# Causal masks added by products of the scores' own tile shape from a strip of shifted identities, and all layer norms applied on ScalarE

## The chip, the cores and the metric

The kernel runs on 8 cores of one Trainium2 chip. Each core takes 4 of the 32 samples and needs nothing from the others. The metric is the device time, in microseconds, of the slowest core.

## The reference

One decoder layer with the layer norm behind each of its three parts. x is 32 x 256 x 256, the context is 32 x 120 x 256, all in float32.

```python
def _layernorm(x, axis=-1, eps=1e-05):
    m = jnp.mean(x, axis=axis, keepdims=True)
    v = jnp.var(x, axis=axis, keepdims=True)
    return (x - m) / jnp.sqrt(v + eps)
...
# causal self-attention, 16 heads of 16, scores through a rank of 32
    q_lr = jnp.einsum('bhtd,hdr->bhtr', q, Wq_lsr)
    k_lr = jnp.einsum('bhtd,hdr->bhtr', k, Wk_lsr)
    scores = jnp.einsum('bhir,bhjr->bhij', q_lr, k_lr) * scale
    causal_mask = jnp.triu(jnp.ones((Tq, Tq), dtype=bool), k=1)
    scores = jnp.where(causal_mask, jnp.float32(-jnp.inf), scores)
    attn = jax.nn.softmax(scores, axis=-1)
    y = jnp.einsum('bhij,bhjd->bhid', attn, v)
    return y @ Wo.T + bo
...
# attention to the context: softmax(q k^T), a mask on its columns, and a projection over the tokens
# the third part, on x and on x moved by one token
    r = jax.nn.sigmoid(jnp.einsum('btc,dc->btd', xr, W_r))
    k = jnp.einsum('btc,dc->btd', xk, W_k)
    out = r * jnp.einsum('btc,dc->btd', jnp.square(jax.nn.relu(k)), W_v)
...
    x = _layernorm(x + attention(x))
    x = _layernorm(x + cross_attention(x, ctx_1024))
    x = _layernorm(x + third_part(x))
```

## The kernel before

Each core works on its 4 samples (n = 0 to 3) in a software pipeline: every engine walks through a fixed list of steps, such as `S2.3` (step, sample, part), and semaphores tie the lists together. The self-attention scores of a sample are made in 6 chunks of 128 x 1024, twice: `S` (queries by keys, from which VectorE takes the row maxima) and `T` (keys by queries with the shift in, from which ScalarE takes the exponentials). Each head's product has a stationary operand of 63 or 64 rows by 128 columns out of `stack`, in the upper or the lower half of the rows in turn; the operands come into the three `stack` buffers by DMA, after these were cleared (`blank0` to `blank2`). Behind the scores of a chunk `causal_mask` adds -1e30 to the two 64 x 64 triangles on the diagonal by four products in bfloat16. The two `ps_wide` tiles of a chunk are freed by VectorE (`max`) or ScalarE (`exp`). A layer norm is statistics on VectorE, a power of -0.5 on GpSimd (`dev`), and the application: on VectorE for the first two norms of a sample (`norm` in the list of VectorE), on ScalarE for the third, after VectorE made the bias -mean * rstd (`move`).

Of the kernel before, what the change touches and what calls it, by code (L numbers as in the profile page):

```python
# [7 lines left out]
BF16 = mybir.dt.bfloat16  # L8
I32 = mybir.dt.int32
ALU = mybir.AluOpType  # L10
# [3 lines left out]
P = 128  # L14
# [11 lines left out]
EDGE = 64  # L26
# [5 lines left out]


SP_ORDER = """
    wq0 lsr0 square0 x0 wk0 cols0 wv0 x1 wx0 small0 x2 spread0.2 spread0 spread0.4 spread0.5 spread0.3 spread0.1
    ctx2 ctx1 spread1 spread1.2 x3 spread1.5 spread1.1 spread1.4 spread1.3 wo0 res0 ctx0 wxv0 shift0 spread2.1
    spread2.5 spread2.2 spread2.3 spread2 spread2.4 ctx3 spread3.5 res1 shift1 spread3.2 res2 spread3.3 res3
    spread3.1 wf0 spread3 spread3.4 shift2 shift3 store0 store0.1 store1 store1.1 store2 store2.1 store3 store3.1
"""
PE_ORDER = """  # L40
    lsr0 fold0 bias0 q0 k0 wx0 v0 q1 k1 v1 S0.2 S0 k2 S0.4 S0.3 q2 S0.1 S0.5 k3 S1.2 S1 S1.4 S1.3 c0 T0.2 T0 S1.1
    T0.3 kx0 S1.5 T0.4 PV0 T0.1 T0.5 q3 S2.2 S2 PV0.1 S2.3 v2 S2.4 T1.2 v3 T1 S2.1 vx0 S2.5 z0 T1.3 T1.4 PV1 T1.5
    T1.1 kx1 S3.2 S3 PV1.1 T2.2 xt0 T2 S3.3 kx2 S3.4 sc0 S3.1 S3.5 z1 T2.3 T2.4 PV2 T2.1 T2.5 vx1 g0 PV2.1 T3.2 xt1
    zz0 T3 sc1 z2 kx3 T3.3 vx2 PV3 T3.4 g1 T3.1 zz1 T3.5 xt2 PV3.1 xx0 vx3 sc2 z3 kf0 g2 rf0 zz2 xt3 xx1 sc3 vf0 xx2
    g3 kf1 zz3 rf1 kf2 vf1 xx3 rf2 vf2 kf3 rf3 vf3
"""
ACT_ORDER = """
    xhi0 qhi0 xhi1 khi0 qhi1 xhi2 vpad0 khi1 xhi3 khi2 vpad1 qhi2 exp0.2 exp0 exp0.3 khi3 exp0.4 exp0.1 exp0.5 kxc0
    qhi3 exp1.2 exp1 vpad2 vpad3 exp1.3 exp1.4 vxc0 exp1.5 exp1.1 exp2.2 kxc1 exp2 xtc0 kxc2 aexp0 exp2.3 exp2.4
    anrm0 exp2.1 exp2.5 vxc1 gc0 xtc1 exp3 exp3.2 aexp1 exp3.3 anrm1 kxc3 vxc2 gc1 exp3.4 exp3.1 exp3.5 xtc2 xxc0  # L50
    aexp2 vxc3 anrm2 gc2 relu0 sq0 tanh0 xtc3 xxc1 aexp3 anrm3 xxc2 gc3 relu1 sq1 relu2 tanh1 xxc3 sq2 tanh2 relu3
    sq3 tanh3 norm0.2 norm1.2 norm2.2 norm3.2
"""
DVE_ORDER = """
    blank1 blank0 lsrc0 folded0 biasc0 weight0.1 weight0.2 qlo0 klo0 bvrep0 blank2 wxc0 qlo1 max0.2 max0 klo1 max0.4
    max0.3 max0.1 max0.5 turn0 max1.2 max1 max1.4 max1.3 klo2 qlo2 cc0 max1.1 max1.5 klo3 turn1 out0 max2.2 max2
    max2.3 qlo3 max2.4 out0.1 max2.1 max2.5 turn2 res0 out1 norm0 max3.2 max3 out1.1 max3.3 max3.4 smax0 max3.1
    max3.5 srec0 turn3 res1 out2 norm1 out2.1 ress0 smax1 res2 srec1 norm0.1 norm2 out3 ress1 out3.1 smax2 mixk0
    mixr0 srec2 res3 norm1.1 norm3 ress2 smax3 norm2.1 srec3 gate0 mixk1 mixr1 mixk2 ress3 mixr2 norm3.1 stat0 gate1
    mixk3 mixr3 gate2 stat1 stat2 gate3 move0.2 move1.2 stat3 move2.2 move3.2  # L60
"""
POOL_ORDER = """
    zero0 rows1 xlo0 rows0 xlo1 consts0 xlo2 xlo3 zrow0 rows2 resc0 dev0 resc1 dev1 resc2 dev0.1 dev2 half0 delta0
    resc3 dev1.1 dev3 dev2.1 delta1 delta2 sum0 dev3.1 delta3 sum1 sum2 dev0.2 dev1.2 sum3 dev2.2 dev3.2
"""
NARROW = (0, 1)
CHUNKS = 6
# [2 lines left out]
def steps_of(order):  # L70

    steps = []
    for word in order.split():
        place, _, part = word.partition(".")
        stage = place.rstrip("0123456789")
        steps.append((stage, int(place[len(stage):]), int(part or 0)))
    return steps
# [26 lines left out]
def decoder_layer(nc, x, x_turned, ctx_turned, mask_in, weights, lsr_turned, columns, rows_in, squares, edges, out):  # L104
# [7 lines left out]
    with es:  # L112
        def sb(name, shape, dt=F32):
            return es.enter_context(nc.sbuf_tensor(name, shape, dt))
# [4 lines left out]
        def sem(name):  # L119
            return es.enter_context(nc.semaphore(name))  # L120
# [4 lines left out]
        def ring(name, number, shape, dt=F32):  # L125
            return [sb(f"{name}{r}", shape, dt) for r in range(number)]
# [4 lines left out]

        square = sb("square", [P, 2, P])
        ident, same_head = square[:, 0, :], square[:, 1, :]
        identb = sb("identb", [P, P], BF16)
        mask_s = sb("mask_s", [P, 4, EDGE], BF16)
        mask_t = sb("mask_t", [P, 4, EDGE], BF16)
        ones_row = sb("ones_row", [1, P])
# [26 lines left out]
        p = sb("p", [P, CHUNKS, 1024])  # L164
# [23 lines left out]
        x2 = ring("x2", B, [P, NT, C])  # L188
# [56 lines left out]
        consts_ready = sem("consts_ready")  # L245
# [122 lines left out]
        def _(pe):  # L368
# [144 lines left out]

            def causal_mask(c, target, mask, first):

                for quarter in range(2):
                    for half in range(2):
                        r = slice(64 * half, 64 * half + 64)
                        o = target[64 * quarter:64 * quarter + 64, half * 512:(half + 1) * 512]
                        n, at_b = (4, EDGE * quarter) if c in NARROW else (2, first + EDGE * quarter)  # L520
                        o = o.rearrange("p (n w) -> p n w", n=n)[:, :, at_b:at_b + EDGE]
                        last = nc.tensor.matmul(o, identb[r, 64 * half:64 * half + 64], mask[r, 0:n, :],  # L522
                                                start=False, stop=True, skip_group_check=True)
                return last

            def S(n, c):
                target = wide_free("S", n, c)
                for s in range(2):
                    pe.wait_ge(parts_spread[s], 16 * 3 * (n + 1))
                if n < RING:  # L530
                    pe.wait_ge(rows_loaded[n], 16 * 2)
                if n == 0:
                    pe.wait_ge(consts_ready, 1)
                chunk_scores(n, c, target, 0)
                causal_mask(c, target, mask_s, P).then_inc(s_filled, 1)

            def T_(n, c):
                target = wide_free("T", n, c)
                pe.wait_ge(shift_loaded[n % TAIL], turn_of(n, TAIL) * 16 * (P // BLOCK))
                chunk_scores(n, c, target, 1)  # L540
                causal_mask(c, target, mask_t, 0).then_inc(t_filled, 1)
# [490 lines left out]
        @block.gpsimd  # L1032
        def _(pool):
            def consts(n, part):
                done = [0]

                def link(ins):

                    done[0] += 1
                    ins.then_inc(consts_step, 1)  # L1040
                    pool.wait_ge(consts_step, done[0])

                for t, value in ((ones_row, 1.0), (neg_half, -0.5)):
                    link(nc.gpsimd.memset(t[:], value))
                link(nc.gpsimd.memset(mask_s[:], 0.0))
                link(nc.gpsimd.memset(mask_t[:], 0.0))
                for half in range(2):
                    r = slice(64 * half, 64 * half + 64)
                    for m, sign in ((mask_s, 1), (mask_t, -1)):
                        link(nc.gpsimd.affine_select(out=m[r], in_=m[r], compare_op=ALU.is_ge, fill=MASKED, base=0,  # L1050
                                                     pattern=[[0, 4], [-sign, EDGE]], channel_multiplier=sign))
                pool.wait_ge(loaded["loaded_square"], 16)
                nc.gpsimd.tensor_copy(identb[:], ident).then_inc(consts_ready, 1)

            def dev(n, i):

                pool.wait_ge(var_done[i], n + 1)
                if n == 0:
                    pool.wait_ge(consts_ready, 1)
                nc.gpsimd.tensor_tensor(rstd[n][:, i], var[n][:, i], neg_half[:], ALU.pow).then_inc(rstd_done[i], 1)  # L1060

            stages = {"consts": consts, "dev": dev}
            for stage, n, part in steps_of(POOL_ORDER):
                if stage in LOADS:
                    LOADS[stage](pool, n)
                elif stage in EITHER:
                    EITHER[stage](pool, nc.gpsimd, n, part)
                else:
                    stages[stage](n, part)
# [82 lines left out]
```

## Time and profile before

| what | value |
| --- | --- |
| time, median of 3 runs | 155.82 us (152.09 to 155.82) |
| the profiled execution: its time | 152.42 us |
| the profiled execution: span of its slowest core | 150.6 us (8 cores: 147.2 to 150.6 us) |
| TensorE (PE) busy | 128.6 us, 85% of the span |
| VectorE (DVE) busy | 106.9 us, 71% |
| ScalarE (ACT) busy | 60.7 us, 40% |
| GpSimd (POOL) busy | 39.0 us, 26% |
| share of the chain that ended last | PE 71%, DVE 13%, DMA 4%, ACT 3% |
| of it the mask products (L522) | 6.0% |
| clears of `stack` (L687), VectorE | 3, 3472 ns each |
| a clear of 128 x 512 float32 on GpSimd (L697) | 524 ns |
| granted TensorE clock, mean of the slowest core | 0.958 |

The span goes from a core's first to its last instruction. Busy times of engines overlap; the chain of work that ended last is the one path through them that sets the end. In 40 slices of the span, TensorE's busy share was

```profile
PE   0337996999799999999999999999999989999700
...
PEclk9999999999995599999999999999999999999975
```

where each digit is a slice of 3.8 us in tenths, and PEclk the granted clock in tenths of full speed.

### The profile page before, as it was taken

The page shows a single profiled execution, that of the slowest core. Times are in us where ns is not written, and L with a number is a line of the kernel's source. Part 1 is how long each engine was busy: PE and PEld are TensorE (multiplying, and loading weights), DVE is VectorE, ACT ScalarE, POOL GpSimd, SP SyncE. Part 2 cuts the span into 40 slices and gives each one's busy share as a digit, 9 for nine tenths or more (in the row PEclk, how much of TensorE's full clock was granted, in tenths as well). Part 3 has the DMA queues.
Part 4 walks back from the last instruction along what each step waited for, and adds up shares of the span by engine and source line. Part 5 has one row for each costly group of instructions (what it writes and reads, how often), then busy time and mean ns, then how long its engine had stood idle before and what let it go on. Part 6 is the DMA issues. An engine that isn't in the chain of part 4 may idle for free.

```text
span 150.6 us, 3086 instructions; the slowest of 8 cores (147.2 to 150.6 us)
## 1 busy us (share of the span) xinstructions
PE 128.6 (85%) x1150; PEld 100.9 (67%) x1150; DVE 106.9 (71%) x221; ACT 60.7 (40%) x113; POOL 39.0 (26%) x62
## 2 busy tenths in 40 slices
PE   0337996999799999999999999999999989999700
PEld 0237996888457677876768776876678768887500
DVE  5757359597974548966887984776688689959530
ACT  3010326105054280255544283754643654251382
POOL 5360274170030000002200050133082046243460
PEclk9999999999995599999999999999999999999975
DMA  4793088839565045891000000000000000000044
GB/s 107 198 276 101 15 333 229 326 102 214 167 223 174 4 122 164 233 264 70 4 0 4 0 4 4 0 2 7 0 0 0 0 4 0 0 0 0 0 139 139
DMA packets 9087, 13.67 MB, mean 91 GB/s; under 512 B 1844, under 2 KB 3513, under 8 KB 9049
## 3 DMA queue, kind: packets, MB, share of 16 engines
q1 hardware_dynamic: 8881, 13.09, 28.3%
q0 software_dynamic: 192, 0.39, 1.0%
q8 instruction: 9, 0.15, 0.4%
q14 instruction: 5, 0.04, 0.1%
HBM read 6.07 MB, written 1.05 MB: 47 GB/s over the span
## 4 chain that ended last, share of the span: by engine, by line
PE 71%; DVE 13%; DMA 4%; ACT 3%; issue 3%; POOL 2%; SPq 1%; ACTq 0%; DVEq 0%
PE ps_wide L509 15%; PE ps_m L475 9%; PE ps_m L556 8%; PE ps_m L450 6%; PE ps_wide L522 6%; PE ps_m L467 5%; DVE stack L687 5%; PE ps_m L459 3%; PE ps_m L582 3%; PE ps_m L592 3%; DMA square<-in_squares 3%; PE ps_m L613 3%; PE ps_m L624 2%; DVE turned_in L1004 2%; PE ps_m L602 2%
## 5 line engine op out<-in xcount | busy, mean ns | idle before, releaser
L912 DVE TENSOR_REDUCE row_max<-ps_wide 128x4 fp32r<-128x1024 f32 (+1 forms) x24 | 28.5, 1220 | 11.6 <-PE ps_wide L522 11.5
L760 ACT ACTIVATE p<-ps_wide 128x1024 f32<-128x1024 f32 x24 | 23.7, 1023 | 30.7 <-PE ps_wide L522 30.6
L509 PE MATMUL ps_wide<-stack 63*128 63x128 f32 (+3 forms) x256 | 27.7, 316 | 1.3 <-DVE row_max L912 1.0
L509 PEld LDWEIGHTS ps_wide<-stack 63*128 63x128 f32 (+1 forms) x256 | 18.6, 193 | 9.2 <-issue 4.0
L1060 POOL TENSOR_TENSOR rstd<-var,neg_half 128x2 f32<-128x2 f32 x12 | 9.0, 750 | 61.1 <-DVE var L955 61.1
L475 PE MATMUL ps_m<-w_whole,turned_in 128*128 128x256 f32 x64 | 15.4, 384 | 0.0
L556 PE MATMUL ps_m<-p,v_pad 128*32 128x256 f32 (+1 forms) x256 | 13.3, 354 | 0.0
L475 PEld LDWEIGHTS ps_m<-w_whole,turned_in 128*128 128x128 f32 x64 | 11.7, 190 | 1.6
L687 DVE MEMSET stack<- 128x4096 f32 x3 | 10.4, 3472 | 3.3 <-PEq L1138 1.7
L556 PEld LDWEIGHTS ps_m<-p,v_pad 128*32 128x32 f32 x256 | 7.6, 116 | 4.7 <-issue 1.8
L932 DVE STREAM_TRANSPOSE yu<-ps_m 128x512 f32<-128x512 f32 x8 | 5.7, 715 | 5.6 <-PE ps_m L556 5.5
L664 POOL TENSOR_TENSOR xT_lo<-x_in,xT_hi 128x512 fp32r<-128x512 f32 x4 | 5.1, 1272 | 14.2 <-ACT xT_hi L717 14.2
L467 PE MATMUL ps_m<-turned_in,w_whole 128*128 128x256 f32 x32 | 7.7, 384 | 0.7 <-DVE turned_in L1004 0.7
L725 ACT ACTIVATE parts<-ps_m,bq_fold 128x256 fp32r<-128x256 f32 x8 | 3.4, 477 | 11.5 <-PE ps_m L450 11.5
L671 POOL TENSOR_TENSOR stream<-stream,c 128x512 f32<-128x512 f32 x4 | 5.1, 1269 | 11.2 <-DVE c L882 11.2
L475 PE MATMUL ps_m<-w_whole,mixed 128*128 128x256 f32 x32 | 7.6, 379 | 0.0
L678 POOL TENSOR_TENSOR mixed<-x2T 128x512 f32<-128x512 f32 x4 | 4.3, 1065 | 12.1 <-ACT x2T L801 12.1
L467 PEld LDWEIGHTS ps_m<-turned_in,w_whole 128*128 128x128 f32 x32 | 5.9, 190 | 2.2 <-issue 1.4
L947 DVE BATCH_NORM_STATS2 bn<-stream 128x6 f32<-128x256 f32 x16 | 6.0, 418 | 1.4 <-POOL stream L683 1.2
L475 PEld LDWEIGHTS ps_m<-w_whole,mixed 128*128 128x128 f32 x32 | 5.9, 190 | 0.8
L522 PE MATMUL ps_wide<-mask_t,identb 64*64 64x128 bf16 (+1 forms) x96 | 6.5, 261 | 0.0
L522 PE MATMUL ps_wide<-mask_s,identb 64*64 64x128 bf16 (+1 forms) x96 | 6.5, 261 | 0.0
(112 smaller groups left out, 256.1 us busy)
## 6 DMA issues: line engine op xcount, KB each, us to landing
stack<-parts SPq DMA_DIRECT2D x24, 256.0 KB, 2.9
x_in<-in_x_turned SPq DMA_DIRECT2D x4, 256.0 KB, 4.7
stream<-in_x SPq DMA_DIRECT2D x4, 256.0 KB, 3.3
out_x<-stream SPq DMA_DIRECT2D x8, 128.0 KB, 1.8
p<-in_weights SPq DMA_DIRECT2D x3, 256.0 KB, 6.2
w_whole<-in_weights SPq DMA_DIRECT2D x1, 768.0 KB, 7.2
p<-in_weights SPq DMA_DIRECT2D x1, 512.0 KB, 7.6
w_whole<-in_weights SPq DMA_DIRECT2D x1, 512.0 KB, 6.8
```

Source lines behind the costliest of these rows:

```text
L450: last = nc.tensor.matmul(bank[:, a * T:(a + 1) * T], ww, ss, start=(e == 0), stop=(e == len(terms) - 1))
L467: last = nc.tensor.matmul(bank[:, a * T:(a + 1) * T], wT[w][:, k, a * P:(a + 1) * P], src[:, k, :], start=(k == 0), stop=(k == KC - 1))
L475: last = nc.tensor.matmul(bank[:, j * C:(j + 1) * C], src[:, k, j * P:(j + 1) * P], wT[w][:, k, :], start=(k == 0), stop=(k == KC - 1))
L509: nc.tensor.matmul(target[:, at_h:at_h + width], stack[slot_of(n)][r0:r0 + rows_n, left, h // 2, rows_at:rows_at + P], stack[slot_of(n)][r ...
L522: last = nc.tensor.matmul(o, identb[r, 64 * half:64 * half + 64], mask[r, 0:n, :], start=False, stop=True, skip_group_check=True)
L556: last = nc.tensor.matmul(bank[VW * j:VW * (j + 1), at_g + T - width:at_g + T], v_pad[slot_of(n)][:, tile, h, :], p[:, c, at_h:at_h + widt ...
L687: ops.memset(stack[n][:].bitcast(F32), 0.0).then_inc(stack_cleared[n], 1)
L760: nc.scalar.activation(p[:, c, :], wide_of("T", n, c)[:], ACT.Exp).then_inc(exp_done[c], 1)
L912: nc.vector.tensor_reduce(at[:, :, j0:j0 + nj, tile], wide_of("S", n, c)[:].rearrange("p (g j w) -> p g j w", j=nj, g=2), AX_X, ALU.max, n ...
L932: nc.vector.transpose(turned, bank_of("PV", n, half)[:]).then_inc(yu_turned[half], 1)
L947: last = nc.vector.bn_stats(bn[n][:, i, j, :], src[:, j, :])
L1060: nc.gpsimd.tensor_tensor(rstd[n][:, i], var[n][:, i], neg_half[:], ALU.pow).then_inc(rstd_done[i], 1)
```

## The change

The mask products now have the tile shape of the scores: a stationary operand of 64 rows by 128 columns, cut from a strip `ident_wide` of 192 columns whose middle 64 hold an identity in each half of the rows and whose outer columns are zero. Each of them writes all 128 partitions of the output, adding zero to the half that it doesn't mask. GpSimd makes the strip in `consts`. The first and second norm of each sample are applied on ScalarE, as the third was, with a `move` on VectorE ahead of each. The clears `blank1` and `blank2` go from VectorE to GpSimd, `zero0` from GpSimd to VectorE, and the lists of all five engines are put in a new order.

```diff
@@ -32,36 +32,36 @@
 SP_ORDER = """
-    wq0 lsr0 square0 x0 wk0 cols0 wv0 x1 wx0 small0 x2 spread0.2 spread0 spread0.4 spread0.5 spread0.3 spread0.1
...
+    square0 lsr0 wq0 x0 wk0 cols0 ctx0 wx0 wv0 x1 small0 spread0.2 spread0 spread0.4 spread0.1 spread0.5 spread0.3
...
 """
 PE_ORDER = """
-    lsr0 fold0 bias0 q0 k0 wx0 v0 q1 k1 v1 S0.2 S0 k2 S0.4 S0.3 q2 S0.1 S0.5 k3 S1.2 S1 S1.4 S1.3 c0 T0.2 T0 S1.1
-    T0.3 kx0 S1.5 T0.4 PV0 T0.1 T0.5 q3 S2.2 S2 PV0.1 S2.3 v2 S2.4 T1.2 v3 T1 S2.1 vx0 S2.5 z0 T1.3 T1.4 PV1 T1.5
...
+    lsr0 fold0 bias0 q0 k0 wx0 q1 v0 k1 kx0 S0.2 S0 v1 S0.3 v2 S0.4 S0.1 S0.5 k2 S1.2 S1 q2 S1.3 S1.4 k3 T0.2 T0 vx0
+    S1.1 T0.3 c0 S1.5 T0.4 PV0 T0.1 T0.5 q3 S2.2 S2 S2.3 PV0.1 T1.2 T1 v3 S2.4 S2.1 z0 T1.3 T1.4 PV1 S2.5 T1.1 kx1
...
 """
 ACT_ORDER = """
-    xhi0 qhi0 xhi1 khi0 qhi1 xhi2 vpad0 khi1 xhi3 khi2 vpad1 qhi2 exp0.2 exp0 exp0.3 khi3 exp0.4 exp0.1 exp0.5 kxc0
-    qhi3 exp1.2 exp1 vpad2 vpad3 exp1.3 exp1.4 vxc0 exp1.5 exp1.1 exp2.2 kxc1 exp2 xtc0 kxc2 aexp0 exp2.3 exp2.4
-    anrm0 exp2.1 exp2.5 vxc1 gc0 xtc1 exp3 exp3.2 aexp1 exp3.3 anrm1 kxc3 vxc2 gc1 exp3.4 exp3.1 exp3.5 xtc2 xxc0
-    aexp2 vxc3 anrm2 gc2 relu0 sq0 tanh0 xtc3 xxc1 aexp3 anrm3 xxc2 gc3 relu1 sq1 relu2 tanh1 xxc3 sq2 tanh2 relu3
-    sq3 tanh3 norm0.2 norm1.2 norm2.2 norm3.2
+    xhi0 qhi0 khi0 xhi1 vpad0 qhi1 khi1 xhi2 kxc0 vpad1 xhi3 vpad2 khi2 qhi2 exp0.2 exp0 exp0.3 khi3 exp0.4 exp0.1
+    exp0.5 vxc0 qhi3 exp1.2 exp1 exp1.3 exp1.4 vpad3 exp1.1 norm0 kxc1 exp1.5 xtc0 exp2.2 vxc1 aexp0 anrm0 vxc2
+    exp2.3 exp2 gc0 exp2.4 norm1 exp2.1 exp2.5 xtc1 exp3.2 exp3 exp3.3 aexp1 anrm1 exp3.4 exp3.1 gc1 kxc2 exp3.5
+    norm2 norm0.1 xtc2 xxc0 aexp2 kxc3 anrm2 norm1.1 gc2 relu0 xxc1 norm3 sq0 xtc3 tanh0 vxc3 aexp3 anrm3 relu1 gc3
+    norm2.1 xxc2 sq1 tanh1 norm3.1 relu2 xxc3 sq2 tanh2 norm0.2 relu3 sq3 tanh3 norm1.2 norm2.2 norm3.2
 """
 DVE_ORDER = """
-    blank1 blank0 lsrc0 folded0 biasc0 weight0.1 weight0.2 qlo0 klo0 bvrep0 blank2 wxc0 qlo1 max0.2 max0 klo1 max0.4
-    max0.3 max0.1 max0.5 turn0 max1.2 max1 max1.4 max1.3 klo2 qlo2 cc0 max1.1 max1.5 klo3 turn1 out0 max2.2 max2
-    max2.3 qlo3 max2.4 out0.1 max2.1 max2.5 turn2 res0 out1 norm0 max3.2 max3 out1.1 max3.3 max3.4 smax0 max3.1
-    max3.5 srec0 turn3 res1 out2 norm1 out2.1 ress0 smax1 res2 srec1 norm0.1 norm2 out3 ress1 out3.1 smax2 mixk0
-    mixr0 srec2 res3 norm1.1 norm3 ress2 smax3 norm2.1 srec3 gate0 mixk1 mixr1 mixk2 ress3 mixr2 norm3.1 stat0 gate1
-    mixk3 mixr3 gate2 stat1 stat2 gate3 move0.2 move1.2 stat3 move2.2 move3.2
+    blank0 lsrc0 folded0 biasc0 weight0.1 qlo0 klo0 bvrep0 wxc0 weight0.2 zero0 qlo1 max0.2 max0 klo1 max0.3 max0.4
+    max0.1 max0.5 turn0 max1.2 max1 max1.3 max1.4 klo2 qlo2 max1.1 cc0 max1.5 klo3 turn1 out0 max2.2 max2 max2.3
+    out0.1 qlo3 max2.4 max2.1 res0 max2.5 move0 turn2 out1 max3.2 max3 smax0 max3.3 out1.1 max3.4 srec0 max3.1 res1
+    max3.5 turn3 move1 out2 ress0 out2.1 smax1 move0.1 srec1 res2 out3 move2 ress1 out3.1 smax2 mixk0 move1.1 srec2
+    res3 mixr0 move3 ress2 mixk1 smax3 mixr1 srec3 gate0 move2.1 stat0 ress3 mixk2 move3.1 gate1 mixr2 stat1 mixk3
+    move0.2 mixr3 gate2 move1.2 stat2 gate3 move2.2 stat3 move3.2
 """
 POOL_ORDER = """
-    zero0 rows1 xlo0 rows0 xlo1 consts0 xlo2 xlo3 zrow0 rows2 resc0 dev0 resc1 dev1 resc2 dev0.1 dev2 half0 delta0
-    resc3 dev1.1 dev3 dev2.1 delta1 delta2 sum0 dev3.1 delta3 sum1 sum2 dev0.2 dev1.2 sum3 dev2.2 dev3.2
+    blank1 rows1 xlo0 rows0 xlo1 consts0 xlo2 blank2 xlo3 rows2 zrow0 resc0 resc1 half0 dev0 dev1 resc2 dev0.1 dev2
+    delta0 dev1.1 resc3 dev3 delta1 dev2.1 sum0 delta2 dev3.1 dev0.2 sum1 delta3 dev1.2 sum2 dev2.2 sum3 dev3.2
 """
@@ -131,7 +131,7 @@
 
         square = sb("square", [P, 2, P])
         ident, same_head = square[:, 0, :], square[:, 1, :]
-        identb = sb("identb", [P, P], BF16)
+        ident_wide = sb("ident_wide", [P, 3, EDGE], BF16)
         mask_s = sb("mask_s", [P, 4, EDGE], BF16)
         mask_t = sb("mask_t", [P, 4, EDGE], BF16)
         ones_row = sb("ones_row", [1, P])
@@ -513,13 +513,14 @@
 
             def causal_mask(c, target, mask, first):
 
+                columns_of = ident_wide[:].rearrange("p a e -> p (a e)")
                 for quarter in range(2):
                     for half in range(2):
                         r = slice(64 * half, 64 * half + 64)
-                        o = target[64 * quarter:64 * quarter + 64, half * 512:(half + 1) * 512]
                         n, at_b = (4, EDGE * quarter) if c in NARROW else (2, first + EDGE * quarter)
-                        o = o.rearrange("p (n w) -> p n w", n=n)[:, :, at_b:at_b + EDGE]
-                        last = nc.tensor.matmul(o, identb[r, 64 * half:64 * half + 64], mask[r, 0:n, :],
+                        o = target[:, half * 512:(half + 1) * 512].rearrange("p (n w) -> p n w", n=n)[:, :, at_b:at_b + EDGE]
+                        at_i = EDGE * (1 - quarter)
+                        last = nc.tensor.matmul(o, columns_of[r, at_i:at_i + P], mask[r, 0:n, :],
                                                 start=False, stop=True, skip_group_check=True)
                 return last
 
@@ -1049,8 +1050,9 @@
                     for m, sign in ((mask_s, 1), (mask_t, -1)):
                         link(nc.gpsimd.affine_select(out=m[r], in_=m[r], compare_op=ALU.is_ge, fill=MASKED, base=0,
                                                      pattern=[[0, 4], [-sign, EDGE]], channel_multiplier=sign))
+                link(nc.gpsimd.memset(ident_wide[:], 0.0))
                 pool.wait_ge(loaded["loaded_square"], 16)
-                nc.gpsimd.tensor_copy(identb[:], ident).then_inc(consts_ready, 1)
+                nc.gpsimd.tensor_tensor(ident_wide[:, 1], ident[:, 0:EDGE], ident[:, EDGE:P], ALU.add).then_inc(consts_ready, 1)
 
             def dev(n, i):
 
```

## Rows read from the trace of the kernel before

**Rows 1.** Chain that ended last, first 28 us: start us, us, engine, tile, line.

```profile
5.93 3.47 DVE stack L687
...
21.93 3.47 DVE stack L687
```

**Rows 2.** The same chain: score products (L509) and mask products (L522).

```profile
40.20 0.18 PE ps_wide L522 x4
...
55.20 0.43 PE ps_wide L509 x4
...
63.77 0.23 PE ps_wide L522 x4
```

**Rows 3.** The same chain, tail: a second norm, and a third one.

```profile
120.61 0.70 POOL rstd L1060
121.33 0.82 DVE x L987
...
145.65 1.09 ACT stream L822 x2
```

More of the change, by code:

```diff
@@ L34 @@
 SP_ORDER = """
-    wq0 lsr0 square0 x0 wk0 cols0 wv0 x1 wx0 small0 x2 spread0.2 spread0 spread0.4 spread0.5 spread0.3 spread0.1
-    ctx2 ctx1 spread1 spread1.2 x3 spread1.5 spread1.1 spread1.4 spread1.3 wo0 res0 ctx0 wxv0 shift0 spread2.1
-    spread2.5 spread2.2 spread2.3 spread2 spread2.4 ctx3 spread3.5 res1 shift1 spread3.2 res2 spread3.3 res3
-    spread3.1 wf0 spread3 spread3.4 shift2 shift3 store0 store0.1 store1 store1.1 store2 store2.1 store3 store3.1
+    square0 lsr0 wq0 x0 wk0 cols0 ctx0 wx0 wv0 x1 small0 spread0.2 spread0 spread0.4 spread0.1 spread0.5 spread0.3
@@ L39 @@
+    x2 x3 spread1.2 spread1.4 spread1.5 spread1 spread1.1 spread1.3 wxv0 shift0 spread2.5 wo0 spread2.1 spread2
+    spread2.3 res0 spread2.2 ctx2 spread2.4 wf0 shift1 res1 spread3.1 spread3.3 ctx1 spread3.2 spread3 res2 res3
+    spread3.4 spread3.5 ctx3 shift2 shift3 store0 store0.1 store1 store1.1 store2 store2.1 store3 store3.1
 """
 PE_ORDER = """
-    lsr0 fold0 bias0 q0 k0 wx0 v0 q1 k1 v1 S0.2 S0 k2 S0.4 S0.3 q2 S0.1 S0.5 k3 S1.2 S1 S1.4 S1.3 c0 T0.2 T0 S1.1
-    T0.3 kx0 S1.5 T0.4 PV0 T0.1 T0.5 q3 S2.2 S2 PV0.1 S2.3 v2 S2.4 T1.2 v3 T1 S2.1 vx0 S2.5 z0 T1.3 T1.4 PV1 T1.5
@@ L43 @@
-    T1.1 kx1 S3.2 S3 PV1.1 T2.2 xt0 T2 S3.3 kx2 S3.4 sc0 S3.1 S3.5 z1 T2.3 T2.4 PV2 T2.1 T2.5 vx1 g0 PV2.1 T3.2 xt1
-    zz0 T3 sc1 z2 kx3 T3.3 vx2 PV3 T3.4 g1 T3.1 zz1 T3.5 xt2 PV3.1 xx0 vx3 sc2 z3 kf0 g2 rf0 zz2 xt3 xx1 sc3 vf0 xx2
-    g3 kf1 zz3 rf1 kf2 vf1 xx3 rf2 vf2 kf3 rf3 vf3
+    lsr0 fold0 bias0 q0 k0 wx0 q1 v0 k1 kx0 S0.2 S0 v1 S0.3 v2 S0.4 S0.1 S0.5 k2 S1.2 S1 q2 S1.3 S1.4 k3 T0.2 T0 vx0
+    S1.1 T0.3 c0 S1.5 T0.4 PV0 T0.1 T0.5 q3 S2.2 S2 S2.3 PV0.1 T1.2 T1 v3 S2.4 S2.1 z0 T1.3 T1.4 PV1 S2.5 T1.1 kx1
@@ L46 @@
+    T1.5 S3.2 xt0 vx1 S3 sc0 S3.3 PV1.1 T2.2 vx2 S3.4 S3.1 z1 T2.3 T2 g0 S3.5 T2.4 PV2 T2.1 T2.5 zz0 xt1 PV2.1 T3.2
+    T3 sc1 T3.3 T3.4 z2 PV3 T3.1 g1 kx2 T3.5 zz1 PV3.1 xt2 xx0 kx3 sc2 z3 kf0 g2 xx1 zz2 rf0 xt3 vx3 sc3 vf0 kf1 g3
+    zz3 xx2 rf1 vf1 kf2 xx3 rf2 vf2 kf3 rf3 vf3
 """
 ACT_ORDER = """
-    xhi0 qhi0 xhi1 khi0 qhi1 xhi2 vpad0 khi1 xhi3 khi2 vpad1 qhi2 exp0.2 exp0 exp0.3 khi3 exp0.4 exp0.1 exp0.5 kxc0
-    qhi3 exp1.2 exp1 vpad2 vpad3 exp1.3 exp1.4 vxc0 exp1.5 exp1.1 exp2.2 kxc1 exp2 xtc0 kxc2 aexp0 exp2.3 exp2.4
```

## The prediction

> From about 28 us to 111 us the chain of waits is almost all TensorE; ahead of that and behind it the other engines and the transfers set the pace. So the change can pay in three places.
>
> Front. Two clears of `stack` on VectorE lie on the chain, 3.47 us each: one ahead of the fold of the query weights, one ahead of the copy that frees a bank for v0 [rows 1]. Both find VectorE free after the change, as blank1 and blank2 go to GpSimd. Not all of 6.9 us comes back: the fold then waits for its weights, and TensorE was only about 40% idle around the second. I count 3.5 us.
>
> Masks. Four products take 0.18 us with 128 columns and 0.23 us with 256, so they overlap; score products of the 64 x 128 shape take 0.43 us for four of 256 columns, 107 ns each, one behind the other [rows 2]. With that shape the masks cost between half and all of the columns' time: 0.11 to 0.21 us in the 32 chunks with 128 columns, 0.21 to 0.43 us in the 16 with 256. That is from 2.6 us less to 4.2 us more. I take half a microsecond more.
>
> Norms. In the tail an application on VectorE took 0.82 us, the two on ScalarE 1.09 us and need a bias step ahead [rows 3]. One or two of them lie on the tail's chain: 0.8 us more. In the middle they are hidden, and VectorE, 71% busy, loses up to eight such applications, 6.6 us of work; I give 0.8 us for that.
>
> Sum: 3.5 - 0.5 - 0.8 + 0.8 = 3.0 us less than the 152.1 to 152.4 us of the lowest and the profiled run, 149.2 us.
>
> The strongest way to the other side: the mask products run one behind the other at full column time, 4.2 us more, and GpSimd's clears (eight times 0.52 us each) hold up the first x and eat half of the front's gain, which ends at about 154 us.
>
> I predict 149.2 us, between 145.5 and 153.5 us. Faster by over 2%: 0.48; within 2%: 0.43; slower by over 2%: 0.09.

## The result: 6.4% faster

The changed kernel takes 142.88 us, median of 4 runs (142.76 to 144.77); the kernel before took 154.95 us in the same comparison (152.09 to 155.82). Some executions run at a lower granted clock and are slower; the ratio is 0.936, with a 95% interval of 0.923 to 0.949, over the others alone, in which the kernel before took 152.1 and 154.1 us. Against the 152.1 to 152.4 us of its lowest and its profiled run 9 to 10 us are gone, where 3.0 were forecast. The profiled execution took 144.77 us, its slowest core a span of 142.9 us (cores 6 and 7 had a granted clock of 0.81 from 125 to 135 us; the other six ended at 140.3 to 141.0 us).

The head of its page:

```profile
span 142.9 us, 3095 instructions; the slowest of 8 cores (140.3 to 142.9 us)
PE 123.8 (87%) x1150; PEld 99.7 (70%) x1150; DVE 95.9 (67%) x217; ACT 68.4 (48%) x129; POOL 45.4 (32%) x59
PE   0659869989999989999999999999899989999700
PEclk9999999999999999999999999999999999888875
PE 79%; DVE 6%; DMA 4%; issue 3%; POOL 2%; SPq 1%; ACT 1%; POOLq 1%; ACTq 0%
```

VectorE lost 11 us of work and ScalarE got 8 us more, as the change moves it. TensorE's busy time went from 128.6 to 123.8 us with the same 1150 products. And the two slices at half clock in the middle of the row PEclk are gone.

The chain that ended last (start us, us, what), front and end, to be read against [rows 1] and [rows 3]. L411 makes the folded bias, L450 the first q and k, L509 scores:

```profile
3.04 6.33 DMA cols<-in_columns
9.41 1.02 PE ps_m L411 x4
10.42 5.20 PE ps_m L450 x24
...
24.78 0.43 PE ps_wide L509 x4
...
139.08 0.17 DVE moved L980
139.28 0.60 ACT stream L823
```

No clear of `stack` is on the chain any more; ahead of the first q product stands the load of `cols` now. The first score product starts at 24.8 us, where it started at 27.7 us on the core shown before.

TensorE alone, in order of time (start us, us, line, out<-in): two chunks and what follows them, first before, then after. What counts is the distance from start to start, since the ends are modelled and overlap.

```profile
60.25 0.50 PE L509 MATMUL ps_wide<-stack 63*128 63x256 f32 x4
60.69 0.25 PE L522 MATMUL ps_wide<-mask_s,identb 64*64 64x128 bf16 x4
60.87 0.50 PE L509 MATMUL ps_wide<-stack 64*128 64x256 f32 x4
61.30 0.25 PE L522 MATMUL ps_wide<-mask_t,identb 64*64 64x128 bf16 x4
61.48 0.39 PE L459 MATMUL ps_m<-hi_Wv,xT_hi 128*128 128x256 f32 x1
```

```profile
62.40 0.50 PE L509 MATMUL ps_wide<-stack 63*128 63x256 f32 x4
62.74 0.29 PE L523 MATMUL ps_wide<-mask_s,ident_wide 64*128 64x128 bf16 x4
62.84 0.64 PE L509 MATMUL ps_wide<-stack 64*128 64x128 f32 x8
63.33 0.39 PE L523 MATMUL ps_wide<-mask_t,ident_wide 64*128 64x256 bf16 x4
63.65 1.15 PE L583 MATMUL ps_m<-ctxT,wx_fold 128*128 128x120 f32 x8
```

And a chunk of 128-column scores ahead of another one, before (core 2):

```profile
60.25 0.66 PE L509 MATMUL ps_wide<-stack 64*128 64x128 f32 x8
60.84 0.30 PE L522 MATMUL ps_wide<-mask_t,identb 64*64 64x256 bf16 x4
61.07 0.66 PE L509 MATMUL ps_wide<-stack 63*128 63x128 f32 x8
```

Before, four score products and four mask products took 0.62 us (60.25 to 60.87), whatever came next (60.87 to 61.48 ahead of other work). After, they take 0.44 us (62.40 to 62.84) when the next piece of work is another chunk: 0.34 us until the masks can start instead of 0.44, and 0.10 us from the masks to the next scores instead of 0.18. The masks' own columns have not become fewer; each of them now even fills twice as many columns of the array. What is gone is a wait at each change between the 64 x 128 and the 64 x 64 shape. When work of a third shape follows, the last wait stays, and only the one ahead of the masks is saved: 0.32 us from the 256-column masks to `kx`, the keys of the context (63.33 to 63.65), where the masks of the old shape took 0.24 us.

### The profile page after: what moved, and what is told of

The parts are those of the page before. It is cut to its first block, busy times and chain, and to the rows that moved or that the text cites. A ratio compares the mean times of both kernels' runs of the same rounds, so it can differ in the third digit from the quotient of the medians.

```text
span 142.9 us, 3095 instructions; the slowest of 8 cores (140.3 to 142.9 us)
## 1 busy us (share of the span) xinstructions
PE 123.8 (87%) x1150; PEld 99.7 (70%) x1150; DVE 95.9 (67%) x217; ACT 68.4 (48%) x129; POOL 45.4 (32%) x59
## 4 chain that ended last, share of the span: by engine, by line
PE 79%; DVE 6%; DMA 4%; issue 3%; POOL 2%; SPq 1%; ACT 1%; POOLq 1%; ACTq 0%
PE ps_m L475 15%; PE ps_wide L509 14%; PE ps_m L450 10%; PE ps_m L557 8%; PE ps_wide L523 5%; PE ps_m L459 5%; DMA cols<-in_columns 4%; PE ps_m L467 4%; PE ps_m L625 3%; PE ps_m L603 3%; PE ps_m L614 3%; PE ps_m L593 3%; PE ps_m L583 3%; PE ps_m L438 3%; DVE row_max L913 2%
## 5 line engine op out<-in xcount | busy, mean ns | idle before, releaser
L761 ACT ACTIVATE p<-ps_wide 128x1024 f32<-128x1024 f32 x24 | 23.8, 1021 | 22.9 <-PE ps_wide L523 22.9
L509 PE MATMUL ps_wide<-stack 63*128 63x128 f32 (+3 forms) x256 | 25.2, 304 | 1.3 <-DVE row_max L913 1.3
L509 PEld LDWEIGHTS ps_wide<-stack 63*128 63x128 f32 (+1 forms) x256 | 17.9, 186 | 7.1 <-issue 3.4
L475 PE MATMUL ps_m<-w_whole,turned_in 128*128 128x256 f32 x64 | 16.2, 399 | 0.0
L475 PEld LDWEIGHTS ps_m<-w_whole,turned_in 128*128 128x128 f32 x64 | 12.3, 198 | 2.1 <-issue 0.4
L557 PE MATMUL ps_m<-p,v_pad 128*32 128x256 f32 (+1 forms) x256 | 12.2, 329 | 0.0
L823 ACT ACTIVATE stream<-stream,moved,rstd 128x256 f32<-128x256 f32 x16 | 8.7, 594 | 4.1 <-DVE moved L980 4.1
L557 PEld LDWEIGHTS ps_m<-p,v_pad 128*32 128x32 f32 x256 | 7.1, 109 | 4.3 <-issue 0.8
L475 PE MATMUL ps_m<-w_whole,mixed 128*128 128x256 f32 x32 | 8.4, 410 | 0.3 <-DVE mixed L1005 0.3
L684 POOL TENSOR_TENSOR stream<-mixed,x 128x512 f32<-128x512 f32 x4 | 5.2, 1310 | 10.1 <-DVE mixed L1020 10.1
L523 PE MATMUL ps_wide<-mask_s,ident_wide 64*128 64x128 bf16 (+1 forms) x96 | 7.8, 240 | 0.0
L523 PE MATMUL ps_wide<-mask_t,ident_wide 64*128 64x128 bf16 (+1 forms) x96 | 7.7, 239 | 0.0
```

Source lines behind the costliest of these rows:

```text
L475: last = nc.tensor.matmul(bank[:, j * C:(j + 1) * C], src[:, k, j * P:(j + 1) * P], wT[w][:, k, :], start=(k == 0), stop=(k == KC - 1))
L509: nc.tensor.matmul(target[:, at_h:at_h + width], stack[slot_of(n)][r0:r0 + rows_n, left, h // 2, rows_at:rows_at + P], stack[slot_of(n)][r ...
L523: last = nc.tensor.matmul(o, columns_of[r, at_i:at_i + P], mask[r, 0:n, :], start=False, stop=True, skip_group_check=True)
L557: last = nc.tensor.matmul(bank[VW * j:VW * (j + 1), at_g + T - width:at_g + T], v_pad[slot_of(n)][:, tile, h, :], p[:, c, at_h:at_h + widt ...
L761: nc.scalar.activation(p[:, c, :], wide_of("T", n, c)[:], ACT.Exp).then_inc(exp_done[c], 1)
L823: last = nc.scalar.activation(t[n][:, j, :], t[n][:, j, :], ACT.Identity, bias=moved[n][:, i, j:j + 1], scale=rstd[n][:, i, j:j + 1])
```

## The experiments

Each kernel has 8 cores, and every core's stage times can be read from its own trace: the first start of a score product (L509), and the last start of a product of probabilities and values (L556 or L557). The rows for one core before (core 2, full clock until its tail) and one after (core 0); behind the three durations stand the first and the last start in us:

```profile
L509 PE MATMUL ps_wide<-stack x256: 268/277/384, 27.8 to 103.3; 63*128 63x256 f32 x32, 63*128 63x128 f32 x32, 64*128 64x256 f32 x32, 64*128 64x128 f32 x32
L556 PE MATMUL ps_m<-p,v_pad x256: 272/326/403, 47.8 to 105.5; 128*32 128x256 f32 x64, 128*32 128x128 f32 x64
```

```profile
L509 PE MATMUL ps_wide<-stack x256: 268/277/386, 24.1 to 93.9; 63*128 63x256 f32 x32, 63*128 63x128 f32 x32, 64*128 64x256 f32 x32, 64*128 64x128 f32 x32
L557 PE MATMUL ps_m<-p,v_pad x256: 272/326/404, 45.0 to 96.5; 128*32 128x256 f32 x64, 128*32 128x128 f32 x64
```

Front, score stage and tail of all kernels, on a core whose granted clock was 1.00 all through the score stage (in the last kernel 1.00 from the first score product on), in us; the last column is the kernel's time:

| kernel | front | score stage | tail | span of that core | time |
| --- | --- | --- | --- | --- | --- |
| before | 27.8 | 77.7 | 41.7 | 147.2 | 152.1 to 152.4 |
| before, new masks | 26.9 | 74.2 | 41.6 | 142.7 | 149.3 to 149.4 |
| before, clears moved | 21.6 | 77.8 | 41.5 | 140.9 | 151.6 |
| before, new masks, clears moved | 22.3 | 74.2 | 41.6 | 138.1 | 144.65 |
| after | 24.1 | 72.4 | 43.8 | 140.3 | 142.88 |
| after, old masks | 25.2 | 76.4 | 43.5 | 145.1 | 146.98 |
| after, two norms on VectorE | 23.8 | 72.3 | 43.5 | 139.6 | 142.27 |
| after, clears not moved | 33.1 | 72.5 | 43.8 | 149.4 | 152.05 |

The front runs to the first score product, the tail from the last product of probabilities and values. The front differs by up to 2.2 us among the cores of one kernel, the score stage by 0.1 us at full clock. So a front is better read as a mean over the cores: 27.3 us before, 27.5 with the new masks, 22.6 with the clears moved, 22.6 with both, 24.6 after.

### The new masks alone, in the kernel before

```diff
-        identb = sb("identb", [P, P], BF16)
+        ident_wide = sb("ident_wide", [P, 3, EDGE], BF16)
...
-                        o = target[64 * quarter:64 * quarter + 64, half * 512:(half + 1) * 512]
...
+                        o = target[:, half * 512:(half + 1) * 512].rearrange("p (n w) -> p n w", n=n)[:, :, at_b:at_b + EDGE]
...
-                        last = nc.tensor.matmul(o, identb[r, 64 * half:64 * half + 64], mask[r, 0:n, :],
+                        last = nc.tensor.matmul(o, columns_of[r, at_i:at_i + P], mask[r, 0:n, :],
```

> The kernel before with the new mask products alone; orders, clears and norms as before. Theory 1 (shape): what the masks cost before was less their own time than the change of tile shape on both sides of them. In the trace before, a chunk that is followed by another chunk takes 0.61 us from its first score product to the next one's (256 columns), in the trace after 0.44 us; a chunk followed by other work goes from 0.61 to 0.56 us, one of 128-column scores stays at 0.83 us. With 21 such junctions in this order that is 21 x 0.17 + about 27 x 0.03 = 4.4 us less, and a score run right behind a mask starts 0.14 us sooner. Theory 2 (the masks' own time): only the step from mask to next product shrinks, 0.18 to 0.13 us in 32 chunks, 1.6 us less. Both leave the front where it is, first score product at 27.7 us. Theory 3 (clock): most of what the middle gained is the stretch of half clock at 41 to 55 us, about 3.4 us, and it is gone only if the granted clock of that stretch is 1.00 here.

Measured: ratio 0.981 (0.979 to 0.984), 2.8 us less. On cores at full clock the score stage went from 77.7 to 74.2 us. TensorE of one of them (core 3) in the score stage:

```profile
57.81 0.66 PE L509 MATMUL ps_wide<-stack 64*128 64x128 f32 x8
58.31 0.39 PE L523 MATMUL ps_wide<-mask_t,ident_wide 64*128 64x256 bf16 x4
58.46 0.64 PE L509 MATMUL ps_wide<-stack 63*128 63x128 f32 x8
58.94 0.40 PE L523 MATMUL ps_wide<-mask_s,ident_wide 64*128 64x256 bf16 x4
59.27 1.12 PE L593 MATMUL ps_m<-w_whole,ctxT 128*120 128x256 f32 x4
```

A chunk of 128-column scores takes 0.65 us ahead of another chunk (57.81 to 58.46) and 0.81 us ahead of other work (58.46 to 59.27); before it took 0.82 to 0.83 us in both places. Theory 1 had granted this kind of chunk nothing. Its mechanism holds all the same, and theory 2, 1.6 us from the masks' own time, falls. The forecast of 4.4 us was too high by 0.9: between 36 and 40 us TensorE sits idle for 1.27 us in place of 0.96, so part of what it saves there it waits for row maxima. The half clock was gone on four cores and not on the other four (spans of 142.7 to 147.6 us), so the masks alone don't take it away, and the kernel's time, which is the slowest core's, shows less than the 3.5 us.

### The clears alone, in the kernel before

```diff
 DVE_ORDER = """
-    blank1 blank0 lsrc0 folded0 biasc0 weight0.1 weight0.2 qlo0 klo0 bvrep0 blank2 wxc0 qlo1
+    blank0 lsrc0 folded0 biasc0 weight0.1 weight0.2 qlo0 klo0 bvrep0 wxc0 zero0 qlo1
...
 POOL_ORDER = """
-    zero0 rows1 xlo0 rows0 xlo1 consts0 xlo2 xlo3
+    blank1 rows1 xlo0 rows0 xlo1 consts0 xlo2 blank2 xlo3
...
```

> The kernel before with blank1 and blank2 on GpSimd and zero0 on VectorE, all else as before. Theory (front): the clears alone bring the first score product from 27.7 to about 25 us and the end forward by the same 2.5 to 3 us, since TensorE is the chain from there on. Rival (order): the front's gain in the new kernel comes from its new lists, and with the clears alone the first score product moves by under 1 us. The middle, from first score product to the last product of probabilities and values, keeps its 81 us, less up to 3.4 us if the stretch of half clock goes.

Measured: ratio 0.996 (0.993 to 0.998), 0.7 us less. And yet the first score product came forward by 4.7 us on the average of the cores, beyond the forecast of 2.5 to 3 us; on core 6 it stood at 21.6 us, against 27.8 us on the one core before that kept full clock. The spans and mean granted clocks of two of its cores:

```profile
core 3: 149.7 us, clock 0.923
...
core 6: 140.9 us, clock 0.982
```

Stretches of 4 us (from and to, length, then busy us and number of instructions of TensorE, its weight loads, VectorE, ScalarE and GpSimd, then the granted clock, the transfers' share and GB/s), first core 3, then core 6 of the same execution:

```profile
28.00:32.00 4.00, 4.00 (x47) 3.23 (x46) 3.04 (x5) 2.06 (x5) 1.29 (x7) 1.00 0.91 235
32.00:36.00 4.00, 3.05 (x30) 2.08 (x27) 4.00 (x4) 0.00 (x0) 0.00 (x0) 0.80 0.43 138
36.00:40.00 4.00, 4.00 (x21) 2.27 (x20) 2.44 (x6) 0.65 (x1) 1.07 (x1) 0.50 0.81 303
```

```profile
32.00:36.00 4.00, 3.05 (x26) 1.79 (x22) 4.00 (x5) 0.00 (x0) 0.00 (x0) 1.00 0.40 130
36.00:40.00 4.00, 3.67 (x46) 2.73 (x46) 3.04 (x6) 2.45 (x3) 1.28 (x1) 1.00 0.88 325
```

Both cores pause for about 1 us between 32 and 36 us, where TensorE waits for row maxima. On core 3 these are the waits (in brackets the idle time ahead of the products and what ended it):

```profile
33.10 0.50 PE L510 MATMUL ps_wide<-stack 63*128 63x256 f32 x4 [0.51 <-DVE row_max L913]
34.23 0.69 PE L510 MATMUL ps_wide<-stack 63*128 63x256 f32 x4 [0.45 <-DVE row_max L913]
```

Core 6 stays at full clock and ends 6.3 us ahead of the core before that did so too (140.9 against 147.2 us). Core 3 falls to 0.50, that is 1.2 GHz in place of 2.4, does 21 products in the stretch where core 6 does 46, and ends 8.8 us behind core 6, 8.1 of them in the score stage. Seven of eight cores fell. So the clears are worth more than was forecast for them, 4.7 us by the mean of the fronts and 6.3 us between the two cores at full clock, and the half clock took nearly all of it back. By the Trainium skill (TensorE: Matmul & The Clock Gate, Part 1) the array runs at 1.2 GHz unless its recent activity releases the throttle to 2.4 GHz; the two levels agree with these rows.

### The old masks in the kernel after

The diff of the first experiment, turned round, in the new kernel.

> The kernel after with the old mask products (64 x 64 tiles) put back, all else as after. Theory 1 (shape): 22 junctions x 0.17 us + 26 x 0.03 us = 4.5 us more than the kernel after, near 147.4 us; its score runs behind a mask go back from 0.29 and 0.45 us to 0.43 and 0.59 us. Theory 2 (own time): 1.6 us more, 144.5 us.

Measured: 146.98 us against 142.88, 4.1 us more (ratio to before 0.965, 0.963 to 0.967). The score stage grows by 4.0 us, 72.4 to 76.4, and the starts are those of the kernel before again:

```profile
67.62 0.50 PE L509 MATMUL ps_wide<-stack 64*128 64x256 f32 x4
68.05 0.25 PE L522 MATMUL ps_wide<-mask_t,identb 64*64 64x128 bf16 x4
68.23 0.50 PE L509 MATMUL ps_wide<-stack 63*128 63x256 f32 x4
```

That is 0.61 us from chunk to chunk. Theory 1 holds in the new lists too, and here the full clock is there on all cores with the old masks: the masks are not what keeps it.

### The first two norms on VectorE again, in the kernel after

```diff
 ACT_ORDER = """
...
-    exp1.1 norm0 kxc1 exp1.5 xtc0
+    exp1.1 kxc1 exp1.5 xtc0
...
 DVE_ORDER = """
...
-    out0.1 qlo3 max2.4 max2.1 res0 max2.5 move0 turn2
+    out0.1 qlo3 max2.4 max2.1 res0 max2.5 norm0 turn2
...
```

and so for all eight.

> The kernel after with the first two norms of each sample applied on VectorE again, at the places of their bias steps in VectorE's list, all else as after. If VectorE was a bound of the middle, 6.6 us more work on it costs 1 to 3 us. If TensorE alone is the bound, the middle doesn't move and the tail gets shorter by 0 to 0.8 us, since one application on VectorE takes 0.82 us against 1.1 us and a bias step on ScalarE.

Measured: 142.27 us (ratio to before 0.934, 0.931 to 0.938), 0.6 us less than the kernel after. The score stage is the same, 72.3 against 72.4 us; the tail is shorter by 0.3 to 0.7 us. VectorE was busy for 100.9 us in place of 95.9. Its load was no bound, and this part of the change costs a little.

### Masks and clears together, in the kernel before

> The kernel before with the new mask products and with blank1 and blank2 on GpSimd and zero0 on VectorE; its own lists otherwise, the norms as before. Theory A (two savings and a clock): on a core whose granted clock stays full to the end of the score stage the savings add up: first score product at 21.6 us, 74.3 us from there to the last product of probabilities and values, end at 147.2 - 6.3 - 3.5 = 137.4 us, sooner than the kernel after. On the cores that get half clock behind 33 us (seven of eight with the clears alone, 10 to 20 us long, 5 to 10 us lost) the end is 5 to 10 us later, so that the kernel takes 147 to 149 us, and what the new lists bring is the full clock. Theory B (lists): the new lists save TensorE waiting by themselves, and a core at full clock here ends at 141 us or later. Theory C: the stretch of half clock came with the old masks' changes of shape and is gone here, and the kernel takes about 139 us.

Measured: 144.65 us, median of 5 runs (144.15 to 145.40), against 151.75 us of the lowest run before on that chip. Core 4 kept full clock in the score stage: front 22.3, score stage 74.2, span 138.1 us, 2.2 us less than the shortest of the kernel after in its profiled execution. Core 7 did not:

```profile
32.00:36.00 4.00, 3.10 (x20) 2.17 (x20) 4.00 (x5) 0.00 (x0) 0.00 (x0) 0.71 0.65 232
36.00:40.00 4.00, 4.00 (x28) 2.55 (x26) 1.73 (x5) 1.09 (x2) 1.27 (x1) 0.50 0.79 277
```

It and three more had half clock in the score stage, and its span is 142.2 us. This execution was the mildest: in the other four, five to eight cores had mean clocks of 0.942 to 0.970, where the cores at full clock in the score stage show 0.984 to 0.986. Theory A holds in its mechanism: the two savings add up (147.2 - 6.3 - 3.5 = 137.4 us expected, 138.1 found), theory B falls, and so does C. The kernel's time was forecast too high (147 to 149 us), since the stretches were shorter than with the clears alone. In the kernel after none of the cores shows one in the score stage:

```profile
28.00:32.00 4.00, 3.37 (x42) 2.80 (x40) 3.20 (x5) 1.45 (x3) 4.00 (x4) 1.00 0.72 243
32.00:36.00 4.00, 4.00 (x46) 3.46 (x45) 3.58 (x5) 0.84 (x2) 1.66 (x9) 1.00 0.32 85
36.00:40.00 4.00, 4.00 (x46) 3.48 (x44) 3.48 (x4) 0.84 (x2) 0.00 (x0) 1.00 0.60 130
```

### The clears at their old places, in the kernel after

```diff
 DVE_ORDER = """
-    blank0 lsrc0 folded0 biasc0 weight0.1 qlo0 klo0 bvrep0 wxc0 weight0.2 zero0
+    blank1 blank0 lsrc0 folded0 biasc0 weight0.1 qlo0 klo0 bvrep0 blank2 wxc0 weight0.2
...
 POOL_ORDER = """
-    blank1 rows1 xlo0 rows0 xlo1 consts0 xlo2 blank2 xlo3
+    zero0 rows1 xlo0 rows0 xlo1 consts0 xlo2 xlo3
...
```

> The kernel after with blank1 and blank2 back on VectorE at their old places and zero0 back on GpSimd; lists, masks and norms as after otherwise. If the front's gain is the clears' in any list, the first score product goes from 24.7 us to 28 to 31 us and the kernel to 146 to 149 us. If the new lists would hide the clears, both move by under 1 us. The middle keeps its 72.4 us unless a stretch of half clock appears in it.

Measured: 152.05 us (151.91 to 152.15), 9.2 us more than the kernel after. The first score product moved by 8.6 us on the average of the cores, to 33.1 us, beyond the forecast of 28 to 31. The score stage kept its 72.4 us at full clock on all eight cores. VectorE and TensorE around the second clear, on core 6 (start us, us, what, and in brackets the idle time before it):

```profile
22.86 3.47 DVE L688 MEMSET stack<- 128x4096 f32 x1 [0.78 <-issue]
26.26 0.62 DVE L879 TENSOR_SCALAR wx_fold<-ps_m 128x512 f32<-128x512 f32 x1
26.80 0.40 DVE L850 TENSOR_SCALAR hi_Wv<-p 128x512 fp32r<-128x512 f32 x1
27.24 0.69 DVE L853 TENSOR_TENSOR lo_Wv<-p,hi_Wv 128x512 fp32r<-128x512 f32 x1
28.03 0.55 PE L459 MATMUL ps_m<-hi_Wv,xT_hi 128*128 128x256 f32 x1 [4.45 <-issue]
```

In the new lists v0, k1 and kx0 stand ahead of the first scores, and the split of Wv into `hi_Wv` and `lo_Wv` stands behind the copy `wx_fold`. So the second clear holds up the copy, both parts of the split and with them v0. TensorE sits idle for 4.45 us, and the products behind the pause run at 0.21 us from start to start, in place of 0.12 ahead of it: half clock. The new lists need the clears out of VectorE's list; they are no substitute for moving them.

## Why the prediction was wrong

It said 149.2 us, 3.0 us less, with a range of 145.5 to 153.5 us. Measured were 142.88 us. The direction held; the size did not, and the main reasons are two.

**The masks (forecast 0.5 us more, measured 3.5 to 4.1 us less): the step that failed.** The prediction read 0.43 us for four score products as four times 107 ns, one behind the other, and kept that time as it was; to the new masks, having the scores' shape, it gave half to all of that column time. The 0.43 us was no rate. It held the wait in which TensorE changes from the 64 x 128 shape of the scores to the 64 x 64 shape of the masks: with masks of the scores' shape the masks start 0.34 us behind the same four products, and the scores behind a mask start after 0.10 us in place of 0.18. A chunk ahead of another chunk went from 0.62 to 0.44 us (0.82 to 0.65 for the one with 128-column scores). Shown by the new masks alone in the kernel before, whose score stage went from 77.7 to 74.2 us, and by the old masks put back into the new kernel, 146.98 against 142.88 us. The lower end of the forecast for the masks, 2.6 us less, was not low enough either, since it left out the wait ahead of the masks. The Trainium skill (TensorEngine Tiling (Array Packing), Key Properties) says that a change of tiling mode, not of the tile alone, drains the engine; these starts agree with it. The new masks also write all 128 rows of the output in place of 64, and no run has the one without the other.

**The clock: not in the sum at all.** The row of granted clocks before showed two slices at about half clock near 50 us. Seven of eight cores of the profiled execution had such a stretch, and their score stage took 80.6 to 80.8 us against 77.7 on the core without; that one ended at 147.2 us, the slowest at 150.6. The prediction gave no term to those slices. In the new kernel no core of the profiled execution has half clock in the score stage, and that is 3 us on the slowest core. It went with the new lists. With the old masks put back into the new kernel, with the norms put back, and with the clears put back, all eight cores kept full clock in the score stage each time. The old lists with masks and clears changed left half clock on four of eight cores, whose score stage took 75.7 to 78.1 us against 74.2. In the kernel before with only the clears moved, one core was at 140.9 us and the other seven at 146.4 to 149.7, at half clock for 10 to 20 us.

**The front (forecast 3.5 us, measured 2.8 on the average of the cores): near in sum, off in its parts.** The clears alone bring the first score product forward by 4.7 us on the average, of their 6.9 us on the chain; the prediction granted them half. The new lists put more work ahead of the first scores and give 2 us back (22.6 to 24.6 us). That the sum came near is luck. In the new kernel the moved clears are worth more: with both back in VectorE's list it took 152.05 us, and the front was 8.6 us longer.

**The norms (forecast 0.8 us more in the tail): held, 0.6 us.** With the first two norms back on VectorE the new kernel took 142.27 us. The 0.8 us less that the prediction granted for a lighter VectorE came to nothing: the score stage was 72.3 us against 72.4, for TensorE was the bound.

**The lists: not priced.** At full clock they shorten the score stage by 1.8 us (74.2 to 72.4) and lengthen the front by 2 us and the tail by about 1.4 us, to which the norms add 0.5. On cores at full clock the kernel with old lists, new masks and moved clears is ahead, 138.1 to 139.3 us against 140.3 to 141.0; the kernel's time is that of its slowest core, and there the new lists win, 142.88 against 144.65 us.

**The way to the other side** (masks at full column time, GpSimd's clears holding up the first x) did not come: the clear took 3.51 us on GpSimd against 3.47 on VectorE, and the first x was split at 7.5 us, 1.3 us sooner than before. It was put at about 154 us; its terms add up to 154.6 us, and both lie outside the stated range.

The main cause of the 9 us, then, is the shape changes gone from the score stage, 3.5 to 4 us (77.7 to 74.2 us with the new masks alone). With it come about 3 us of half clock that no longer fall on the slowest core, 2.8 us of front by the mean of the cores (4.7 from the clears, less 2 for the new lists), and 1.8 us of score stage from the new lists; the tail gives 1.9 us back (41.9 to 43.8 us). What is open: why one core falls to half clock and its neighbour in the same kernel does not. In the kernel with the clears alone all eight cores paused for 1 us at the row maxima (waits of 0.51 and 0.45 us), and seven fell during that pause or right behind it. All eight kernels fit this: with the old lists every core's TensorE had two such waits close together, 1.0 to 1.3 us in a stretch of 4 us, and some cores of each kernel fell behind them; with the new lists no such stretch of the score stage had more than 0.7 us of idle time, and none fell there. So the new lists took the pause and the half clock away together; that the pause is the cause was not tried.

## What to carry to other kernels

Read the time of a small product from start to start, and in two surroundings, before it is called a rate. Here a constant 0.1 us on each side of a run of products of another shape was a change of shape, and products that do needless columns in the neighbours' shape were cheaper than small ones. When the granted clock dips in the kernel before, price the dip and compare cores of the same execution at either clock: a saving ahead of it can be real, as the 4.7 us of front here, and still hardly show in the kernel's time, 0.7 us. An engine with much work was no bound where another was on the chain nearly all the time: 5.0 us taken off VectorE (100.9 to 95.9 us busy) bought nothing.

## What was not expected of the hardware

- A change between products of 64 x 128 and of 64 x 64 cost 0.08 to 0.10 us each way, 0.18 us for both, at full clock; 21 such pairs make 3.8 us, and 3.5 of the score stage's 77.7 us went, since part of what is saved turned into waits for row maxima.
- GpSimd clears 128 x 4096 float32 in 3.51 us, VectorE in 3.47 us. From GpSimd's clear of 128 x 512 (524 ns, in slices of 16 columns) 4.2 us had been worked out.
- One kernel's cores, with the same instructions and in one execution, ended at 140.9 and 149.7 us; 8.1 us of it lie in the score stage, where one had full clock and the other fell to 0.50.
